# One kernel, its round schedule rearranged on the PE, ACT and POOL queues: later Silu, split exponentials and index steps, gate and image stages in other rounds

## The edit

Only the order of work changes; every operation stays. On ACT and POOL the Silu of a block and its product come one round after the block's PE product (`SILU_LAG`) instead of in the same round. ACT's 16 exponentials are spread over rounds 0 to 3. POOL's three steps that split the index stand in three rounds, and the casts on ACT move with them. The removal's adding of places moves one round behind `compare`, the deciding comes ahead of the next comparison, and the subtraction on POOL comes two rounds behind `compare`; the first comparison is a round earlier. The early gate products go from rounds 20 to 28 to rounds 36 to 43, and image, moment, norm and block rounds shift by a few rounds. DVE's reciprocals stand at other steps.

```diff
--- before.py
+++ after.py
@@ -57,19 +57,23 @@
 EARLY = SHARED + 2 * BATCH
 
 
-X_ROUND, EXP_ROUND, SHARED_ROUND = 10, 2, 18
-GATE_ROUNDS = [20, 23, 26, 28, 3, 4, 6, 7]
-BATCH_ROUNDS = [22, 39, 1, 2]
-NORM_ROUND, MLP1_ROUND, MLP2_ROUND = 29, 31, 34
+X_ROUND, SHARED_ROUND = 11, 18
+EXP_ROUNDS = 4
+GATE_ROUNDS = [36, 37, 40, 43, 3, 6, 7, 9]
+BATCH_ROUNDS = [22, 38, 1, 2]
+NORM_ROUND, MLP1_ROUND, MLP2_ROUND = 30, 31, 35
 PER_STEP = 2
 LEAD = PER_STEP
 INSIDE = IMAGES - LEAD
 STAGES = 7
 EMBED, TURNED, QUERY, KEYS0, KEYS1, MEMORY, ATTEND = range(STAGES)
-IMAGE_ROUNDS = [0, 9, 12, 15, 17, 21, 24]
-MOMENT_ROUND = 21
-BLOCK_ROUNDS = [23, 25] + [27, 29, 31, 33] + [41, 43, 45, 47] + [3 + 2 * j for j in range(E - 2 * BATCH)]
-DOWN_LAG = 3
+IMAGE_ROUNDS = [0, 10, 12, 16, 20, 21, 24]
+MEAN_LAG, SQUARE_LAG, DEVIATION_LAG, NORM_LAG, PARTS_LAG = 1, 2, 3, 7, 10
+DEVIATION_STEPS = [17, 62]
+MOMENT_STEP = 57
+MOMENT_ROUND = 23
+BLOCK_ROUNDS = [23, 25, 27, 29, 31, 33, 41, 43, 44, 46, 3, 5, 7, 8, 11, 13, 15, 17]
+SILU_LAG, DOWN_LAG = 1, 3
 
 MISC = sorted([(X_ROUND, "x", 0), (SHARED_ROUND, "shared", 0), (NORM_ROUND, "norm", 0), (MLP1_ROUND, "mlp1", 0),
                (MLP2_ROUND, "mlp2", 0)] + [(r, "gate", q) for q, r in enumerate(GATE_ROUNDS)]
@@ -77,12 +81,7 @@
               + [(r, "image", q) for q, r in enumerate(IMAGE_ROUNDS)])
 
 
-NORMALISE_STEP = 14
-
-
-def sort_step(r):
-
-    return 12 * r // 7 + (11 if r <= SHARED_ROUND else 12)
+NORMALISE_STEP = 11
 
 
 def groups_of(k):
@@ -126,9 +125,10 @@
     return k >= 2
 STREAMS = [[0, 4], [1, 5], [2, 6], [3, 7]]
 RUN = 4
+ADD_LAG, DECIDE_LAG, APPLY_LAG = 1, 2, 2
 ORDER = [(pairs[s // ROUNDS], s % ROUNDS + j) for s in range(0, 2 * ROUNDS, RUN) for pairs in STREAMS for j in range(RUN)]
 KILLS = [(pair, r) for pair, r in ORDER if r % RUN == RUN - 1 and r < ROUNDS - 1]
-KILL_ROUNDS = [2 * (ORDER.index(kill) // RUN + 1) + 1 for kill in KILLS]
+KILL_ROUNDS = [2, 5, 7, 9, 11, 13, 15, 17, 27, 29, 31, 33, 35, 37, 39, 41]
 
 
 def after_run(pairs, place):
@@ -139,8 +139,10 @@
 EARLY_GATES = GATES // 2
 FREED_STEPS = [after_run([pair], 1) for pair in range(EARLY_GATES)]
 FOUND_STEP = after_run([0, 1, 2], 2)
-LATE_FLOAT_ROUND, LATE_SPLIT_ROUNDS, LATE_CAST_ROUNDS = 5, [1, 6], [3, 8]
-FLOAT_ROUND, SPLIT_ROUND, CAST_ROUND = 25, 26, 28
+LATE_FLOAT_ROUND = 7
+LATE_SPLIT_ROUNDS = [0, 9]
+LATE_CAST_ROUNDS = [5, 15]
+FLOAT_ROUND, SPLIT_ROUND, CAST_ROUND = 25, 26, 35
 SORT_INCS = 2 * 2 * ROUNDS * (E // 2) - 2 * len(KILLS)
 SPLIT = 3
 
@@ -1300,9 +1302,9 @@
                     for n, stage in enumerate((EMBED, ATTEND)):
                         if r == IMAGE_ROUNDS[stage]:
                             keep_rows(k, stage)
-                        if r == IMAGE_ROUNDS[stage] + 2:
+                        if r == IMAGE_ROUNDS[stage] + SQUARE_LAG:
                             square_rows(k, n)
-                        if r == IMAGE_ROUNDS[stage] + 3:
+                        if r == IMAGE_ROUNDS[stage] + DEVIATION_LAG:
                             row_deviation(k, n)
                     if r in IMAGE_ROUNDS[TURNED:ATTEND]:
                         copy_stage(k, IMAGE_ROUNDS.index(r))
@@ -1322,31 +1324,34 @@
                                 float_index(k - 1, 2)
                             if 1 <= r < n + 1:
                                 copy_candidates(k, r - 1)
-                            if r in evict_rounds(k):
-                                evict(k, evict_rounds(k).index(r))
-                            if r == EXP_ROUND:
-
-                                act.wait_ge(s_nmax, k)
-                                for e in range(E):
-                                    op = nc.scalar.activation(w[p][:, e, :], w[p][:, e, :], ACT.Exp,
-                                                              bias=nmax[:, e:e + 1], accum_out=total[:, e:e + 1])
-                                op.then_inc(s_exp, 1)
-                        for b in blocks_at(k, r):
+                        for b in blocks_at(k, r, SILU_LAG):
                             act.wait_ge(s_h, block_count(k, b))
                             wait(act, s_dn, block_count(k, b) - 2)
                             slot = act_s[b % 2]
                             nc.scalar.activation(slot[:, 0, :], p_h[0:HALF, 0:256], ACT.Silu)
                             nc.scalar.activation(slot[:, 1, :], p_h[0:HALF, 256:512], ACT.Copy).then_inc(s_si, 1)
+                        if gathers(k):
+                            if r in evict_rounds(k):
+                                evict(k, evict_rounds(k).index(r))
+                            if r < EXP_ROUNDS:
+                                if r == 0:
+
+                                    act.wait_ge(s_nmax, k)
+                                for e in range(E // EXP_ROUNDS * r, E // EXP_ROUNDS * (r + 1)):
+                                    op = nc.scalar.activation(w[p][:, e, :], w[p][:, e, :], ACT.Exp,
+                                                              bias=nmax[:, e:e + 1], accum_out=total[:, e:e + 1])
+                                if r == EXP_ROUNDS - 1:
+                                    op.then_inc(s_exp, 1)
                         image_stage(k, r)
                         if sorts(k):
                             if r == FLOAT_ROUND:
                                 float_index(k, 0)
                             if r == CAST_ROUND:
                                 cast_index(k, 0)
+                            if r - DECIDE_LAG in KILL_ROUNDS:
+                                decide(k, KILL_ROUNDS.index(r - DECIDE_LAG))
                             if r in KILL_ROUNDS:
                                 compare(k, parity, KILL_ROUNDS.index(r))
-                            if r - 1 in KILL_ROUNDS:
-                                decide(k, KILL_ROUNDS.index(r - 1))
                             if r == X_ROUND:
                                 copy_xt(k)
                             if r in GATE_ROUNDS and exists(k, (r, "gate", GATE_ROUNDS.index(r))):
@@ -1404,20 +1409,25 @@
                     p = 1 - parity
                     done = UNITS * (k - 1)
 
-                    def split_index(j, c):
+                    def split_index(j, c, step):
 
                         n = PARTS * j + c
-                        pool.wait_ge(s_flt, n + 1)
-                        pool.sem_inc(s_held, 1)
                         whole, floors = digits[:, 1], squares[:].rearrange("p a b -> p (a b)").bitcast(F32)
-                        nc.gpsimd.tensor_scalar(floors, whole, 0.5 - LO / 2, SNAP, ALU.add, ALU.add).then_inc(s_floor, 1)
-                        pool.wait_ge(s_floor, 2 * n + 1)
-                        pool.sem_inc(s_held, 1)
-                        nc.gpsimd.tensor_scalar(floors, floors, SNAP, -1.0, ALU.subtract, ALU.mult).then_inc(s_floor, 1)
-                        pool.wait_ge(s_floor, 2 * n + 2)
-                        nc.gpsimd.tensor_tensor(whole, whole, floors, ALU.add).then_inc(s_idx, 1)
-
-                    def remove(n):
+                        if step == 0:
+                            pool.wait_ge(s_flt, n + 1)
+                            pool.sem_inc(s_held, 1)
+                            nc.gpsimd.tensor_scalar(floors, whole, 0.5 - LO / 2, SNAP, ALU.add, ALU.add)\
+                                .then_inc(s_floor, 1)
+                        if step == 1:
+                            pool.wait_ge(s_floor, 2 * n + 1)
+                            pool.sem_inc(s_held, 1)
+                            nc.gpsimd.tensor_scalar(floors, floors, SNAP, -1.0, ALU.subtract, ALU.mult)\
+                                .then_inc(s_floor, 1)
+                        if step == 2:
+                            pool.wait_ge(s_floor, 2 * n + 2)
+                            nc.gpsimd.tensor_tensor(whole, whole, floors, ALU.add).then_inc(s_idx, 1)
+
+                    def add_places(n):
 
                         wait(pool, s_kill, n)
                         pool.wait_ge(s_below, len(KILLS) * k + n + 1)
@@ -1495,12 +1505,12 @@
                         if not with_image(k):
                             return
                         for n, stage in enumerate((EMBED, ATTEND)):
-                            if u == IMAGE_ROUNDS[stage] + 1:
+                            if u == IMAGE_ROUNDS[stage] + MEAN_LAG:
                                 minus_mean(n)
-                            if u == IMAGE_ROUNDS[stage] + 7:
+                            if u == IMAGE_ROUNDS[stage] + NORM_LAG:
                                 norm_rows(n)
-                        if 0 <= u - IMAGE_ROUNDS[ATTEND] - 8 < 4:
-                            split_rows(u - IMAGE_ROUNDS[ATTEND] - 8)
+                        if 0 <= u - IMAGE_ROUNDS[ATTEND] - PARTS_LAG < 4:
+                            split_rows(u - IMAGE_ROUNDS[ATTEND] - PARTS_LAG)
 
                     def minus_mean_of_experts():
 
@@ -1521,14 +1531,15 @@
                                 minus_mean_of_experts()
```

(23 more changed lines are left out.)

## The program it belongs to

```python
h = tok(x)                                   # patches @ W_lin + b, class token in front
h = h + attn(layernorm(h))                   # (q @ k.T * scale) @ v, no softmax
x2 = layernorm(h)
y = silu(x2 @ sg_w) * (x2 @ su_w) @ sd_w     # shared block
for i in range(16):
    gate_feature = x2 * pe[i] @ gate_w + gate_b
    gate_weight, gate_idx = top_k(gate_feature, 96)
    gate_weight = softmax(gate_weight)
    gathered = take_along_axis(x2, gate_idx)
    y = y + silu((gathered * gate_weight) @ eg_w[i]) * (... @ eu_w[i]) @ ed_w[i]
h = h + silu(layernorm(y) @ m1_w + m1_b) @ m2_w + m2_b
```

## Where the time went without the edit

| | before |
|---|---|
| median of 3 runs | 17947.11 us (17940.9 to 17950.33) |
| profiled execution, its time / span | 17938.72 / 17936.9 us |
| DVE busy | 15990.9 us (89%), 86346 instructions |
| PE busy | 15566.4 us (87%) |
| ACT busy | 14262.9 us (80%) |
| POOL busy | 12240.2 us (68%) |
| chain that ended last | PE 34%, issue 21%, DVE 17%, POOL 16%, ACT 10% |

### One profiled run, no edit

How to read it: one execution, slowest core, us unless ns; L and a number is a source line. 1 busy time by engine, 2 the same in 40 slices (tenths; PEclk the granted TensorE clock), 3 DMA queues, 4 the chain that set the end, 5 groups by cost and what they waited for, 6 DMA issues and landing times.

```text
span 17936.9 us, 339511 instructions
## 1 busy us (share of the span) xinstructions
PE 15566.4 (87%) x66133; PEld 9027.7 (50%) x67356; DVE 15990.9 (89%) x86346; ACT 14262.9 (80%) x29825; POOL 12240.2 (68%) x12350
## 2 busy tenths in 40 slices
PE   5888888888888888888888888888888888888888
PEld 3555555555555555555555555554554454455445
DVE  7888888888888888888888888899999999999996
ACT  4877777777877778777887777888888888888887
POOL 3666666666666666666666666677777777777776
PEclk7999999999999999999999999999999999999999
DMA  1000000000000000000000000000000000000000
GB/s 40 19 20 18 18 20 19 19 19 18 20 19 17 20 19 20 19 17 20 19 20 19 17 20 19 18 14 15 13 15 14 14 14 14 16 13 15 15 14 13
DMA packets 751081, 318.60 MB, mean 18 GB/s; under 512 B 583939, under 2 KB 663779, under 8 KB 748323
## 3 DMA queue, kind: packets, MB, share of 16 engines
q1 hardware_dynamic: 748515, 291.90, 7.6%
HBM read 91.69 MB, written 44.14 MB: 8 GB/s over the span
## 4 chain that ended last, share of the span: by engine, by line
PE 34%; issue 21%; DVE 17%; POOL 16%; ACT 10%; POOLq 1%; ACTq 0%; DVEq 0%; DMA 0%; another core or an unknown queue 0%
PE acc L979 10%; DVE idx L1581 7%; POOL cand L1457 6%; PE p_cand L966 6%; DVE w L1576 5%; DVE g L1595 5%; PE p_h L1015 3%; PE p_y L1027 3%; ACT marks L1232 3%; POOL squares L1413 3%; POOL squares L1416 3%; PE pair L954 2%; PE p_misc L1063 2%; PE pair L953 2%; POOL g L1432 2%
## 5 line engine op out<-in xcount | busy, mean ns | idle before, releaser
L1576 DVE MAX8 w<-g 128x8 f32<-128x192 f32 x19008 | 5769.4, 344 | 1445.6 <-POOL g L1432 1439.9
L1581 DVE FIND_INDEX8 idx<-w,g 128x8 uint16<-128x192 f32 x19008 | 6436.9, 350 | 0.0
L1457 POOL TENSOR_TENSOR cand<-marks,cand 128x512 f32<-128x512 bf16 x4728 | 5487.1, 1163 | 1295.6 <-ACT cand L1238 1294.8
L979 PE MATMUL acc<-cand,gather 128*128 128x512 f32 x9456 | 5105.9, 624 | 1072.7 <-POOL cand L1457 739.0
L1232 ACT ACTIVATE marks<-pair,slot_bias 128x1024 bf16<-128x1024 f32 x4728 | 5236.5, 1108 | 652.1 <-PE pair L954 644.5
L1595 DVE MATCH_REPLACE8 g<-w,g 128x192 f32<-128x192 f32 x14256 | 4762.7, 341 | 0.0
L966 PE MATMUL p_cand<-marks,xbd 128*128 128x512 bf16 x13882 | 3936.2, 390 | 15.7 <-issue 0.7
L1424 POOL TENSOR_TENSOR fate<-below,place 128x384 f32<-128x384 bf16 x1584 | 1453.0, 917 | 2780.8 <-ACT limit L1208 2765.7
L979 PEld LDWEIGHTS acc<-cand,gather 128*128 128x128 f32 x9456 | 1739.8, 196 | 2165.6 <-POOL cand L1457 1051.8
L1238 ACT ACTIVATE cand<-p_cand 128x512 f32<-128x512 f32 x4728 | 2798.4, 592 | 11.0 <-PE p_cand L966 8.1
L966 PEld LDWEIGHTS p_cand<-marks,xbd 128*128 128x128 bf16 x14184 | 1414.8, 100 | 1787.3 <-issue 201.8
(11 more groups left out here) (161 smaller groups left out, 17304.2 us busy)
## 6 DMA issues: line engine op xcount, KB each, us to landing
terms<-digits SPq DMA_DIRECT2D x594, 128.0 KB, 2.3
terms<-squares SPq DMA_DIRECT2D x594, 128.0 KB, 2.4
xbd<-parts_scratch SPq DMA_DIRECT2D x4752, 3.0 KB
patches_b<-in_patches SPq DMA_DIRECT2D x62, 591.0 KB, 3.8
xin<-x_scratch SPq DMA_DIRECT2D x100, 96.0 KB, 1.9
xsh<-x_scratch SPq DMA_DIRECT2D x99, 96.0 KB, 1.9
h1t<-h_scratch SPq DMA_DIRECT2D x99, 96.0 KB, 2.0
out_rows<-res SPq DMA_DIRECT2D x99, 96.0 KB, 1.7
```

What stands on the lines that cost most here:

```text
L979: nc.tensor.matmul(acc[:, :], gather[:, first:first + 128], cand[u % DEEP][:], start=grp == 0, stop=grp == last).then_inc(s_acc, 1)
L1457: nc.gpsimd.tensor_tensor(cand[u % DEEP][:], marks[u % RING][:, 1, :], cand[u % DEEP][:], ALU.mult).then_inc(s_kept, 1)
L1576: nc.vector.max(tops[i], feats[i]).then_inc(s_sort, 1)
L1581: op = nc.vector.max_index(idx[:, 2 * pair + i, 8 * r:8 * r + 8], tops[i], feats[i])
```

## Timing with the edit

Faster: a run takes 5.9% less time than it did.

| | before | after |
|---|---|---|
| median | 17944.01 us | 16892.92 us |
| ratio, 95% interval | | 0.9412 (0.9396 to 0.9429) |
| span of the profiled execution | 17936.9 us | 16895.0 us |
| DVE busy | 15990.9 us | 15966.7 us |
| ACT busy | 14262.9 us | 13933.4 us |

The kernel is 1051 us faster. Every engine does nearly the same work; what fell is DVE's idle time, span less busy, from 1946 to 928 us.

A forecast was written before the change was run, and what follows sets the result against it. It took the ring of PE, ACT and POOL to pace image tiles and DVE nearly the others; 11.5 us from 62 image tiles (713 us) plus 1 us from 37 others gave 17947 - 750 = about 17200 us, range 16750 to 17750.

The forecast's parts named there:

- the two terms that it sized: Per image tile: 8.7 us of ACT waiting for PE products before Silu, and 3.9 us of ACT table loads.
- the ring of PE, ACT and POOL: In image tiles these engines' work on the removed features sets the pace; DVE waits for it, 1440 us in all.
- the 166 us per tile that it took as the limit: DVE alone, near 166 us in every tile, would limit the kernel at about 16650 us.
- The Silu a round behind its product: On ACT, Silu no longer stands behind its PE product: 860 us of waiting, 8.7 us per tile.
- Three table loads fewer: On ACT, two Silu loads and one square-root load per image tile fall: 3 x 1.28 = 3.9 us.
- POOL not adding places in the round of ACT's comparison: POOL's wait there, 2766 us or 28 us per tile, is freed and adds some gain, not sized.
- The caution that this wait hides slack: Much of POOL's 28 us per tile wait at ACT's comparison only hides slack of POOL.
- the price feared on the other side: Removal ends a round later, DVE's six rounds of slack shrink by one: say 3 us per tile, 18250 us; slower 0.12.
- The exponentials: On ACT, some 8 us in one piece by estimate, they no longer hold one round back.
- The tiles without an image: In these 37 tiles DVE has only 5 us idle left; gain 1 us each, 37 us.

## Looking back

### Why the prediction was right in direction and range, and where its sum was wrong

The kernel went from 17944 to 16893 us, 1051 us faster; predicted were 750 us, with a range, 16750 to 17750 us, that held the result. That the sum came as near is in part luck: undone one at a time in the changed kernel, the two terms that it sized gave back 109 us (the Silu) and 100 us (two of three table loads), and what it left out carried the most.

**Main cause.** In every tile DVE works about 161 us, before and after, and the time is that plus what DVE stands. Before, ACT's 16 exponentials in one round and POOL's index splits with ACT's casts crowded into the first nine rounds of a tile; the ring of PE, ACT and POOL fell 20 us behind DVE's sort there, and DVE stood 16.7 us in the first 36 of its 96 steps in an image tile, 15.8 us of it at its first removals (steps 16 to 23). Spreading exponentials, splits and casts over more rounds, put alone into the kernel before, gave 657 of the 1051 us; it took DVE's idle time in those 36 steps to 9.2 us. It also gave all of the gain in the tiles without an image (idle 4.8 to 1.6 us; 1.8 with the whole change). Taken out of the changed kernel one at a time, the spread of the exponentials cost 388 us, and that of the splits with the later casts 524 us.

**What bounds the kernel** was read rightly in part. DVE does wait for the ring in the image tiles, and the gain did come as DVE's idle time (25.7 to 10.9 us). But the prediction said that the ring sets the pace of the whole image tile, as if each microsecond of its work counted. Before, the ring was level with DVE at each tile's end (1.1 us behind in round 46 of 48) and late in two stretches, the first ten rounds and rounds 24 to 35. A microsecond counts where the ring is late and little elsewhere. Nor were the 166 us per tile that it took as the limit one: the tiles without an image fell from 166 to 163 us.

**The Silu a round behind its product** was the largest sized term of the sum, 8.7 us per tile from ACT's 860 us of waiting. It was mis-sized: with the product moved back into Silu's round ACT waited 937 us again, and the time rose by 109 us, 1.1 us per tile. Spread over 18 rounds, most of that wait falls where the ring has slack. In the old rounds it brought nothing that can be told: the old kernel with the spread alone took 17278 us, and with the later Silu and the new removal steps besides 17336 us, inside the interval.

**Three table loads fewer** per image tile, 3.9 us, was right in count: Silu's loads fell from 318 to 198 and the image's square roots' from 123 to 63. With the moments of the experts' sum two rounds earlier, which brings back two of the three, 154 us of ACT's time cost 100 us, so if the loads are what it cost, the term was too large by about a third. The Trainium skill, "ScalarE: Activation LUTs", section "What ACT_TABLE_LOAD costs", gives about 1283 ns for a load and, with a drain, about 2.66 us for a switch to another set. The trace agrees on the load, 1283 ns, and not on the drain: the next activation starts 12 ns after the load (median of the changed kernel's 462, worked out from the trace), so a switch cost 1.3 us here. The same page, section "Table sets: the hidden batching unit", tells to batch activations by set; the later moments do that, and undoing them cost 100 us here.

**POOL not adding places in the round of ACT's comparison** was counted as a help of unknown size. It was none that can be told: with the old removal steps POOL stood 1207 us there instead of 183, and the time rose by 0.2%, with overlapping intervals. The caution that this wait hides slack was right, and so the price feared on the other side, a removal that ends a round later, wasn't there either.

**The exponentials** were named, but given no term of their own, and their estimate, 8 us, was too long: the 16 take ACT 5.7 us in one piece, 7.0 us with their table load. The **index splits** were not named at all. This is the step that failed: the sum was made of waits with large totals (Silu, POOL's places) and not of the rounds in which DVE stands. The two terms left out carry the most, 657 us.

**The tiles without an image** were put at 1 us and gained 3.2 us: of the 4.8 us that DVE stood there, 3.0 lay in the first 36 steps and went with the spread.

**The rest**, some 390 us, lies in the second late stretch and came from the other rounds together. With the spread alone DVE still stood 6.1 us per image tile in steps 36 to 91, with the later Silu and the new removal steps besides 6.2 us, and with the new rounds too 0.1 us: 6 us in each of 62 tiles. In the changed kernel with the old image, moment, norm, MLP and block rounds 407 us were lost, 446 us with the old gate rounds as well; the separate square roots account for some 100 of them, and part is the last block in round 47, whose Silu then comes in round 48 and lengthens the turn to the next tile from 8.6 to 12.6 us. The gates in their old rounds, alone, cost nothing. The parts' losses (exponentials, splits, rounds with gates, Silu, removal) add to more than the gain (388 + 524 + 446 + 109 + 32 = 1499 us), presumably since each that is put back uses up slack that the others needed. How the remainder falls on single rounds of the image and block work is open; it wasn't tried.

### What to carry to other kernels

Where two sides run in step with a bounded lead, find the steps at which the waiting side stands and ask which burst of the other side's work comes just before; there the same work spread over more rounds, or moved to where that side has caught up, pays (here 388 us for 99 pieces of 5.7 us), and a wait with a large total elsewhere is worth little (here 109 us for 937). A part that costs nothing when undone alone may only be using slack that the others made, so test the main suspects also alone on the old kernel.

### What the hardware showed

TensorE's granted clock was not part of the prediction, and it rose with the flatter load, from a mean of 0.942 to 0.965 over the span. At the tile's start shown above, PE worked 4.84 of 8 us while ACT did the exponentials, with a granted clock of 0.81, and in the next 9 us it was 0.60, a mean nearer to the lower of its two levels (1.2 and 2.4 GHz) than to the higher; after, PE worked 6.30 of 8 and 5.43 of 9 us at 1.00, the higher level throughout. With the exponentials in one piece the mean over the span is 0.945. What the clock itself gives of the 1051 us was not measured apart. It isn't what the gain needs everywhere: in the tiles without an image the granted clock was 0.96 before and after, and they gained 3 us each; and with the old image, moment, norm, MLP and block rounds the mean was 0.965, as in the changed kernel, and 407 us were lost. In the image tiles' first rounds the clock rose together with the spread, and there its share stays open.
